# Fetched rows multiplied by a three-operand instruction, and first fetches put behind a wait

**Profiler page.** How to read it: one execution, slowest core, us unless ns; L and a number is a source line. 1 busy time by engine, 2 the same in 40 slices (tenths; PEclk the granted TensorE clock), 3 DMA queues, 4 the chain that set the end, 5 groups by cost and what they waited for, 6 DMA issues and landing times. The chain is left out here.

```text
span 1749.1 us, 27148 instructions
## 1 busy us (share of the span) xinstructions
PE 1598.5 (91%) x10778; PEld 948.0 (54%) x10778; DVE 1137.1 (65%) x2824; ACT 540.3 (31%) x1183; POOL 511.0 (29%) x361
## 2 busy tenths in 40 slices
PE   7988899999999989998988999948989997988998
PEld 3446678888888864433433334413445583447443
DVE  1549798778697465787765665388433984146776
ACT  2332112020211004565655563100124784132100
POOL 0003214050425122777766871082000000013000
PEclk9999899999999999999998999978999998998999
DMA  8900000000000136566566564003210260000000
GB/s 357 208 6 1 2 1 9 2 10 2 8 8 3 32 124 233 179 174 186 169 234 226 177 179 158 1 0 119 74 61 13 84 228 0 7 1 1 13 13 25
DMA packets 79105, 145.48 MB, mean 83 GB/s; under 512 B 41354, under 2 KB 49666, under 8 KB 76418
## 3 DMA queue, kind: packets, MB, share of 16 engines
q1 hardware_dynamic: 58498, 76.61, 13.3%
q0 software_dynamic: 20480, 67.13, 12.7%
HBM read 137.42 MB, written 10.49 MB: 85 GB/s over the span
## 5 line engine op out<-in xcount | busy, mean ns | idle before, releaser
L650 POOL TENSOR_TENSOR peer_bm<-peer_bm,peer_slots 128x512 f32<-128x512 f32 x36 | 109.0, 3028 | 244.6 <-DVE peer_bm L746 244.6
L514 PE MATMUL peer_ps_h<-all_x,layer_down 128*128 128x256 f32 x768 | 179.6, 388 | 0.0
L514 PEld LDWEIGHTS peer_ps_h<-all_x,layer_down 128*128 128x128 f32 x768 | 144.0, 192 | 21.5 <-issue 1.9
L1414 PE MATMUL skills_acc<-skills_hid,skills_w 128*128 128x512 f32 x256 | 128.9, 628 | 28.4 <-DVE skills_hid L1151 28.4
L553 PE MATMUL peer_ps_o<-peer_hg,layer_up 128*128 128x256 f32 x640 | 142.3, 380 | 0.6 <-DVE peer_hg L778 0.6
L595 ACT ACTIVATE peer_hg<-peer_ps_h 128x512 f32<-128x512 f32 x96 | 57.3, 597 | 274.0 <-PE peer_ps_h L514 274.0
L553 PEld LDWEIGHTS peer_ps_o<-peer_hg,layer_up 128*128 128x128 f32 x640 | 120.5, 190 | 20.6 <-issue 3.3
L1467 PE MATMUL skills_ps_g<-all_x,skills_w 128*128 128x512 f32 x256 | 122.7, 602 | 0.0
L1481 ACT ACTIVATE skills_act_g<-skills_ps_g 128x512 f32<-128x512 f32 x96 | 55.8, 596 | 210.2 <-PE skills_ps_g L1467 209.7
L1467 PE MATMUL skills_ps_u<-all_x,skills_w 128*128 128x512 f32 x256 | 120.3, 592 | 0.0
L810 POOL DMA_INDIRECT layer_qw<-expert_rows,all_route x88 | 100.8, 1145 | 46.4 <-issue 25.3
(11 more groups left out here) (413 smaller groups left out, 2903.0 us busy)
## 6 DMA issues: line engine op xcount, KB each, us to landing
four_ring<-in_l_w SPq DMA_DIRECT2D x8, 1024.0 KB, 4.9
quant_w<-in_l_w SPq DMA_DIRECT2D x32, 256.0 KB, 4.3
all_early<-in_l_w SPq DMA_DIRECT2D x26, 256.0 KB, 3.5
four_skill<-in_skills SPq DMA_DIRECT2D x2, 3072.0 KB, 11.7
skills_w<-in_skills SPq DMA_DIRECT2D x2, 3072.0 KB, 11.0
layer_down<-in_down SPq DMA_DIRECT2D x1, 4096.0 KB, 25.7
layer_up<-in_up SPq DMA_DIRECT2D x1, 4096.0 KB, 35.5
expert_rows<-in_up SPq DMA_DIRECT2D x1, 4096.0 KB, 41.2
```

Of the source, the lines that this page charges most:

```text
L514: mm = pe.matmul(ps_h[group % 2][:, r, :], down[:, c, j * P:(j + 1) * P], g.x[:, c, bass.ds(i * PB, PB)], start=(c == 0), stop=(c == C - 1))
L650: pool.tensor_tensor(bm[c % RING][:], bm[c % RING][:], slots[half][:, 2, c * PAIRS:(c + 1) * PAIRS].unsqueeze(2).to_broadcast([P, PAIRS, WJ]),
L1414: mm = pe.matmul(acc[q % 2][c][:], w_down[s][:, m, c * P:(c + 1) * P], hid[j % 4][:], start=(s == 0 and m == 0), stop=(s == 2 and m == M2 ...
```

**Starting point.**

- time, median of 3 runs: 1747.68 us
- time of the profiled execution: 1750.84 us
- its span: 1749.1 us
- TensorE matmul busy: 1598.5 us (91%)
- VectorE busy: 1137.1 us (65%)
- ScalarE busy: 540.3 us (31%)
- GpSimd busy: 511.0 us (29%)
- all indirect fetches on GpSimd (256): 290.5 us busy
- mean granted TensorE clock: 0.958

**Task.**

```python
fs, pk = jax.lax.top_k(all_sc, K)
fi = jnp.take_along_axis(all_idx, pk, axis=-1)     # 8 heads x 8 experts for each token
wd = expert_down[fi]
wu = expert_up[fi]
hidden = jax.nn.gelu(jnp.einsum('btd,bthkd->bthk', xn, wd), approximate=False)
hidden = hidden * jax.nn.relu(fs)
return jnp.einsum('bthk,bthkd->btd', hidden, wu)
```

**Modification.** In the low-rank stage GpSimd waits, before its 24 first fetches, until ScalarE has made its last eviction of that stage (`hs_done` reaches 3). In the skills stage, the product of the fetched rows with their tokens is issued as a three-operand instruction, (row x 1.0) x token, in place of a two-operand one.

```diff
@@ lora, GpSimd
             pool.wait_ge(presets, 3)
+            pool.wait_ge(hs_done, n_blk)
             for n in range(NRING):
                 fetch_rows(pool, g, (g.qw, g.held, g.ring2)[n][:, 0:RROWS * 2 * D].rearrange("p (k n) -> p k n", k=RROWS), n)
@@ skills, VectorE, product(n)
-                dve.tensor_tensor(of, of, x.unsqueeze(1).to_broadcast([P, RROWS, D]), ALU.mult).then_inc(mul_done, 1)
+                dve.scalar_tensor_tensor(out=of, in0=of, scalar=1.0, in1=x.unsqueeze(1).to_broadcast([P, RROWS, D]),
+                                         op0=ALU.mult, op1=ALU.mult).then_inc(mul_done, 1)
```

**Effect.** Change in run time: +0.78%.

The change makes the kernel slower: 1763.94 us, median of 10 runs (1759.2 to 1769.75), against 1750.91 us for the kernel before in 10 runs (1746.6 to 1755.56). The ratio is 1.0078 with a 95% interval of 1.0061 to 1.0095, which is 13.7 us (10.7 to 16.6); the medians themselves lie 13.0 us apart. The profiled execution took 1764.0 us, its span is 1762.3 us and the mean granted clock 0.958, as before. From here on a line number of the kernel after is one above that of before behind the new wait, and two above it behind the new product; in the experiments the numbers shift with their edits.

The account below looks back on a forecast made before the run. The prediction took the low-rank stage to last as long as its slowest engine, which the new wait makes GpSimd: 8.4 us later plus about 1 us estimated, so 1747.7 + 9.4 gives 1757 us, between 1753 and 1762.

Parts of the forecast that it names:

- All engines leave the low-rank stage together, so a late GpSimd delays everybody.: Low-rank stage's end: it lasts as long as its slowest engine, VectorE before; GpSimd has some 11 us to spare.
- The fetches end 8.4 us after VectorE.: Low-rank stage: 24 first fetches begin at 660.86 us, take 30.2 us, end near 691.1 us, 8.4 us after VectorE.
- The next stage starts that much later.: Start of the fetched-row stage, which TensorE begins: delayed by the same 8.4 us.
- About 1 us for stretched fetches and TensorE's restart.: Added to the 8.4 us, an estimate: a few fetches stretched by VectorE, TensorE restarting after a longer pause.
- Nothing gives the time back.: Behind the low-rank stage: later fetches wait for rows the later stage uses up, so they shift along.
- The product does not move.: Product of the fetched rows: the three-operand form again takes 2.29 us on 2048 elements.
- The slope that the forecast drew from its two rows: Product time: 1.04 ns an element between 2290 ns (2048 elements) and 684 ns (512), used to extend to the new product.
- The forecast's way to a faster kernel: Fetched-row stage: three-operand product lets fetches through, some 30 chunks save up to 1 us each, near 1727 us; faster 0.09.
- The sum.: Whole kernel: 8.4 us plus about 1 us, so 1747.7 + 9.4 gives 1757 us.

**Why the prediction was wrong in size and right in kind.**

Forecast was a slower kernel, 1757 us (1753 to 1762); measured were 1763.94 us. The main cause of the measured loss is the new wait in front of GpSimd's 24 first fetches: it makes GpSimd the last engine to leave the low-rank stage. With the wait alone, and the product as it was, the kernel took 1762.11 us against 1749.34 us, a ratio of 1.0074; with the new product alone it took 1748.63 us, a ratio of 0.9998.

**All engines leave the low-rank stage together, so a late GpSimd delays everybody.** Right. TensorE stands still for 14.61 us at the end of the stage, where it stood for 1.97 us before, and the stage is 12.44 us longer (55.94 against 43.50 us). With the whole change, but only 16 of the 24 fetches in the stage, its length went back to 45.89 us and the ratio to 1.0030.

**The fetches end 8.4 us after VectorE.** Nearly right: 693.26 - 683.93 = 9.3 us. The fetches themselves took what was forecast (662.98 to 693.26 us, 30.3 us); the first one began 0.9 us after ScalarE's eviction had ended (662.98 against 662.09 us), and the forecast had it begin at once.

**The next stage starts that much later.** This is the step that failed. It took for granted that GpSimd, once last, leaves the stage as quickly as VectorE did, and so put GpSimd's way out at nothing. VectorE's last addition ended 0.48 us before the next stage's start; GpSimd's last fetch ends 3.79 us before it. That is 3.3 us that the sum did not have. In the trace of the kernel after, the 3.79 us are 2.5 us until the rows of the last fetch have landed (695.8 us), 1.0 us more until GpSimd's drain ends (696.8 us), and 0.25 us until the next stage begins. It could have been read from the trace of before: GpSimd's drain there ends at 656.7 + 18.9 = 675.6 us, 3.8 us after its last fetch (671.82 us) and 1.0 us after that fetch's rows landed (674.6 us). It stood there unnoticed, as VectorE came later still.

That the drain's end goes with the landing is read from traces: in four kernels with 24 fetches and nothing behind them it came 1.022 us after the landing each time. No run delayed the landing alone. Nor is landing the whole of it: with four or sixteen memsets behind the last fetch, the drain took 2.017 us after the last memset both times, the second time some 12 us after the last rows had landed. Why it takes 1.0 us behind the landing in one case and 2.0 us behind a memset in the other stays open. The four memsets of 3.65 us lengthened the way from the last fetch to the drain's end by only 2.3 us (5.85 against 3.55), as the rows land while the memsets run.

**About 1 us for stretched fetches and TensorE's restart.** The fetches were not stretched. TensorE's restart did cost something: from its first transpose to its first score product it needed 6.04 us before (683.22 to 689.26) and 6.86 us after (697.09 to 703.95), with its first eight transposes at a median of 421 ns instead of 273. The granted clock goes with it: before, TensorE had stood still for 1.97 us and these transposes ran at 1.00 (2.4 GHz), with a stretch at 0.50 only behind them, from about 684 to 687.5 us; after, the clock fell to 0.50 (1.2 GHz) while TensorE stood still, and stayed there until about 702 us. The 0.8 us lie within the estimate of 1 us. Such a difference is lost among others further on: from the stage's end to the span's end the two traces differ by 0.7 us the other way.

**Nothing gives the time back.** Right, as far as single traces tell: 1065.2 us from the stage's end to the span's end, against 1065.9 us, where seven kernels' traces go from 1059.5 to 1067.4 us. The later fetches wait for rows that the later stage uses up: GpSimd's first fetch in that stage comes 19.2 us after its start (716.22 - 697.06), against 18.3 us before.

**The product does not move.** Right: 2290 ns in either form, and a fetch that starts during it takes 2.90 us in either form. (The slope that the forecast drew from its two rows is 1.05 ns an element, 1606 ns over 1536, and not 1.04; it changes nothing.) The forecast's way to a faster kernel, by a product that lets fetches through, did not come about: with the new product alone, 27 fetches still took over 1.5 us, as many as before.

**The sum.** The terms as measured are 9.3 us from VectorE's end to GpSimd's, and 3.3 us for the slower exit; VectorE ended 0.2 us earlier counted from the stage's start, which gives the 12.4 us. Forecast were 9.4 us in all, of which 1.0 was the estimate for stretched fetches and the restart. The measured loss is 13.7 us (10.7 to 16.6), so 9.4 us lies below its interval and 12.4 us within. Another 3.2 us of the distance between the forecast 1757 and the measured 1763.94 us is no fault of the mechanism: the kernel before measured 1750.91 us in 10 runs, where the three runs at hand had given 1747.68 us, and a range built on that base, 1753 to 1762 us, left no room for it. On the better base the forecast sum would have given 1760.3 us.

**What to carry to other kernels.**

Where engines leave a stage together, work moved late on an engine that had time to spare is free only up to the moment when that engine becomes the last one; from there it lengthened the stage here by the whole of what it ran over. Add the engine's own way out to that: for GpSimd behind a row of indirect fetches it was 3.8 us here, 2.5 us of it until the last rows had landed, against 0.5 us for VectorE. The end of its drain in the trace shows it even where another engine hides it. A range in microseconds must also hold the uncertainty of the time that it starts from, which here was 3 us between 3 runs and 10.

**What the runs showed of the hardware.**

GpSimd's drain at the end of a stage that ends on indirect fetches ended 1.022 us after the last rows had landed, in four kernels with 24 fetches, and 0.70 us after in the one with 16. With nothing left to land it took 2.017 us, the same to the nanosecond behind 3.65 us and behind 14.71 us of memsets.

A drain of about that length also stands at the end of the skills stage, the other one with fetches, some 140 us after the last fetch: 2.017 us in four of the seven kernels (from 1197.3 us on in the kernel before), 2.002 us in the two with memsets, and 2.670 us in the one with 16 fetches, so it is not one fixed figure. In the stages without fetches there is no such tail. Of the kernel before, four drains took 34 to 46 ns, among them one behind memsets (40 ns, at 1500.5 us) and one behind an all-reduce over the partitions (46 ns, at 1450.0 us), which is also the last instruction of the skills stage; one drain of 3.0 us, from 577.9 us on, only covers GpSimd's last product, which runs from 577.84 for 3.03 us. So the stages with fetches show the 2 us and those without do not, though both kinds of last instruction occur in both; a stage of the same instructions with and without fetches was not tried.
